# Splitting LayerNorm rows into fp16 halves as they lie and turning them by DMA, in an attention and FFN kernel

### What is the reference?

```python
xn = layernorm(x)                                  # x: [4, 512, 512]
q, k, v = split(xn @ Wqkv + bqkv, 3)               # each [4, 512, 128]
attn = softmax(q @ k.T / sqrt(128)) @ v @ Wo + bo  # per sequence
hidden = silu(xn @ gate_w.T) * (xn @ up_w.T)       # gate_w = gate_t * gate_s, [1792, 512]
ffn = hidden @ down_w.T
out = x + attn * silu(ffn)
```

### Which lines change?

The `hi` and `lo` parts are made from `xn` with rows still on the partitions: `xn_hi_rows` by ScalarE (before: the cast by VectorE, from the turned array) and `xn_lo_rows` by GpSimd. SyncE then issues a DMA transpose for each tile of 128 rows and each part, 8 for a sequence, from SBUF to SBUF in fp16. The fp32 transposes on TensorE, their evacuations on ScalarE and the casts on VectorE are gone. The transposes stand in SyncE's order among the loads of x and of the weights, and the split of sequence b+2 stands at another place in the programs of ScalarE and GpSimd. The output rows are staged in the memory of `xn_rows`, where they were in `xnT`.

```diff
@@ -101,7 +101,8 @@
 
         x_sb = sb("x_sb", [P, TT, H], F32)
         xn = sb("xn", [P, TT, H], F32)
-        xnT = sb("xnT", [P, HC, S], F32)
+        xn_rows = sb("xn_rows", [P, 2, TT, H], F16)
+        xn_hi_rows, xn_lo_rows = xn_rows[:, 0], xn_rows[:, 1]
         stats = sb("stats", [P, TT, 6], F32)
         mean_sum = sb("mean_sum", [P, TT], F32)
         mean_gap = sb("mean_gap", [P, TT], F32)
@@ -130,6 +131,7 @@
         oT_hi = sb("oT_hi", [P, S], F16)
         oT_lo = sb("oT_lo", [P, S], F16)
 
+        x_out = xn_rows[:].rearrange("p a t h -> p (a t h)").bitcast(F32).rearrange("p (t h) -> p t h", t=TT)
         gate_tanh = xn[:, 0:2, :]
         gate_act = xn[:, 2:4, :]
         hidden = qkv_f32[:, 0:2, :]
@@ -138,11 +140,10 @@
         pt_f32 = pt_sb[:].rearrange("p a j s -> p (a j s)").bitcast(F32).rearrange("p (n s) -> p n s", n=4)
         half_mix = pt_f32[:, 0:2, :]
         mixed = pt_f32[:, 2:4, :]
-        out_sb = xnT
+        out_sb = x_out
 
         psum = ctx.enter_context(nc.psum_tensor("psum", [P, 8, 512], F32))
 
-        xt_bank = lambda j: psum[:, (0, 1, 3, 2)[j], :]
         pt_bank = lambda j: psum[:, (0, 1, 4, 5)[j], :]
         QV_BANK, KO_BANK = psum[:, 2, :], psum[:, 3, :]
         row_bank = lambda t: psum[:, 4 + t, :]
@@ -183,8 +184,8 @@
 
         ln_step = sem("ln_step")
         xn_made = sem("xn_made")
-        xt_full = sem("xt_full")
-        xt_read = sem("xt_read")
+        xhi_turned = [sem(f"xhi_turned{t}") for t in range(TT)]
+        xlo_turned = [sem(f"xlo_turned{t}") for t in range(TT)]
         xhi_made = sem("xhi_made")
         xlo_made = sem("xlo_made")
         q_full = sem("q_full")
@@ -251,29 +252,40 @@
                     load_x(b, t)
 
 
+            def turn_xn(b):
+                for t in range(TT):
+                    cols = bass.ts(t, P)
+                    sp.wait_ge(xhi_made, b * TT + (t + 1))
+                    sp.dma_start_transpose(xn_hi[:, b, :, cols], xn_hi_rows[:, t, :]).then_inc(xhi_turned[t], 16)
+                    sp.wait_ge(xlo_made, b * TT + (t + 1))
+                    sp.dma_start_transpose(xn_lo[:, b, :, cols], xn_lo_rows[:, t, :]).then_inc(xlo_turned[t], 16)
+
             for t in range(TT):
                 load_x(0, t)
             for n in range(2):
                 sp.dma_start(wqkv_sb[:, bass.ts(n, HC // 2)], wqkv_rows[:, bass.ts(n, HC // 2)]).then_inc(
                     wqkv_loaded[n], 16)
             sp.dma_start(wo_sb[:], wo).then_inc(wo_loaded, 16)
+            turn_xn(0)
             reload_x(1)
             for n in range(3):
                 load_w(0, n)
             sp.dma_start(bo_row[:], bo.to_broadcast([P, H])).then_inc(rows_loaded, 16)
             sp.dma_start(half_down_s[:], down_s.to_broadcast([P, H])).then_inc(rows_loaded, 16)
             reload_x(2)
+            turn_xn(1)
             load_w(1, 0)
             load_w(1, 1)
             load_w(1, 2)
+            reload_x(3)
+            turn_xn(2)
             load_w(2, 0)
             load_w(2, 1)
-            reload_x(3)
             load_w(2, 2)
+            sp.wait_ge(xn_made, B * TT)
+            turn_xn(3)
             for n in range(3):
                 load_w(3, n)
-
-            sp.wait_ge(xn_made, B * TT)
             for t in range(TT):
                 load_x(0, t)
 
@@ -300,10 +312,12 @@
             nc.gpsimd.affine_select(out=identity[:], in_=identity[:], compare_op=ALU.not_equal, fill=1.0,
                                     base=0, pattern=[[-1, P]], channel_multiplier=1).then_inc(identity_made, 1)
 
-            def take_xn_lo(b):
-                for j in range(HC):
-                    pool.wait_ge(xhi_made, b * HC + (j + 1))
-                    nc.gpsimd.tensor_tensor(xn_lo[:, b, j, :], xnT[:, j, :], xn_hi[:, b, j, :],
+            def take_xn_lo(b, first=False):
+                for t in range(TT):
+                    pool.wait_ge(xhi_made, b * TT + (t + 1))
+                    if not first:
+                        pool.wait_ge(xlo_turned[t], b * 16)
+                    nc.gpsimd.tensor_tensor(xn_lo_rows[:, t, :], xn[:, t, :], xn_hi_rows[:, t, :],
                                             ALU.subtract).then_inc(xlo_made, 1)
 
             def take_qkv_lo(b):
@@ -318,13 +332,16 @@
                     nc.gpsimd.tensor_tensor(attn[:, b, t, :], attn[:, b, t, :], bo_row[:],
                                             ALU.add).then_inc(attn_made, 1)
 
-            take_xn_lo(0)
+            take_xn_lo(0, first=True)
+            take_xn_lo(1)
             take_qkv_lo(0)
             pool.wait_ge(rows_loaded, 32)
-            with pool.Fori(0, B - 1) as b:
-                take_xn_lo(b + 1)
+            with pool.Fori(0, B - 2) as b:
                 take_qkv_lo(b + 1)
+                take_xn_lo(b + 2)
                 add_bo(b)
+            take_qkv_lo(B - 1)
+            add_bo(B - 2)
 
             def take_hidden_lo(i, c):
                 pool.wait_ge(hi_made, i * FC + (c + 1))
@@ -341,12 +358,13 @@
 
         @block.scalar
         def _(act):
-            def evacuate_xt(b, chunks=range(HC), first=False):
-                for j in chunks:
-                    act.wait_ge(xt_full, b * HC + (j + 1))
-                    if j == 0 and not first:
-                        act.wait_ge(xlo_made, b * HC)
-                    nc.scalar.activation(xnT[:, j, :], xt_bank(j), ACT.Copy).then_inc(xt_read, 1)
+            def take_xn_hi(b, first=False):
+                for t in range(TT):
+                    act.wait_ge(xn_made, b * TT + (t + 1))
+                    if not first:
+                        act.wait_ge(xlo_made, b * TT)
+                        act.wait_ge(xhi_turned[t], b * 16)
+                    nc.scalar.activation(xn_hi_rows[:, t, :], xn[:, t, :], ACT.Copy).then_inc(xhi_made, 1)
 
             def evacuate_q(b, first=False):
                 act.wait_ge(q_full, b + 1)
@@ -434,11 +452,9 @@
             act.wait_ge(gu_scale_made, 1)
             nc.scalar.activation(qkv_hi[:, 1, 0:FC], gu_scale[:], ACT.Square,
                                  accum_out=square_parts[:, 2:3]).then_inc(squares_made, 1)
-            evacuate_xt(0, range(0, 2), first=True)
+            take_xn_hi(0, first=True)
             act.wait_ge(norm_step, NORM_STEPS)
             for n in range(3):
-                if n == 1:
-                    evacuate_xt(0, range(2, HC))
                 nc.scalar.activation(wqkv_hi[:, :, bass.ts(n, D)], wqkv_sb[:, :, bass.ts(n, D)], ACT.Copy,
                                      scale=w_scale[:, 0:1]).then_inc(wqkv_hi_made, 1)
             nc.scalar.activation(wo_hi[:], wo_sb[:], ACT.Copy, scale=w_scale[:, 1:2]).then_inc(wo_hi_made, 1)
@@ -448,9 +464,10 @@
             evacuate_k(0)
             turn_weights(0, 0)
             evacuate_v(0)
+            take_xn_hi(1)
             turn_weights(0, 1)
-            with act.Fori(0, B - 1) as b:
-                evacuate_xt(b + 1)
+
+            def attend(b, with_layernorm):
                 exponentials(b)
                 turn_weights(b, 2)
                 evacuate_q(b + 1)
@@ -459,8 +476,14 @@
                 turn_weights(b + 1, 0)
                 evacuate_o(b, KO_BANK)
                 evacuate_v(b + 1)
+                if with_layernorm:
+                    take_xn_hi(b + 2)
                 turn_weights(b + 1, 1)
                 evacuate_attn(b, row_bank)
+
+            with act.Fori(0, B - 2) as b:
+                attend(b, True)
+            attend(B - 2, False)
             turn_weights(B - 1, 2)
             exponentials(B - 1)
             act.wait_ge(w_cast, 3 * B)
@@ -531,16 +554,11 @@
             def layernorm_apply(b, first=False):
 
                 dve.wait_ge(ln_step, (b + 1) * LN_STEPS)
-                if not first:
-                    dve.wait_ge(xt_full, b * HC)
                 for t in range(TT):
+                    if not first:
+                        dve.wait_ge(xlo_made, (b - 1) * TT + (t + 1))
                     nc.vector.tensor_scalar(xn[:, t, :], x_sb[:, t, :], mean[:, t:t + 1], rstd[:, t:t + 1],
                                             ALU.subtract, ALU.mult).then_inc(xn_made, 1)
-
-            def take_xn_hi(b, chunks=range(HC)):
-                for j in chunks:
-                    dve.wait_ge(xt_read, b * HC + (j + 1))
-                    nc.vector.tensor_copy(xn_hi[:, b, j, :], xnT[:, j, :]).then_inc(xhi_made, 1)
 
             def take_qkv_hi(b, n):
                 dve.wait_ge((q_read, k_read, v_read)[n], b + 1)
@@ -602,7 +620,6 @@
                                                    in1=bo_row[:], op0=ALU.mult, op1=ALU.add).then_inc(attn_done, 1)
 
             def attend(b, with_layernorm):
-                take_xn_hi(b + 1)
                 softmax(b)
                 if with_layernorm:
                     layernorm_stats(b + 2)
@@ -676,10 +693,7 @@
             dve.wait_ge(norm_step, 2)
             nc.vector.tensor_scalar(w_scale[:], norm_inverse[:], W_SCALE, None, ALU.mult).then_inc(norm_step, 1)
```

(34 more changed lines are left out.)

### What does the profiler show before the change?

One profiled execution on the slowest core, in us unless ns is written; L12 is line 12 of the kernel. 1 busy time (PEld: TensorE's weight loads), 2 busy tenths in 40 slices (PEclk: granted clock), 3 DMA queues, 4 the chain that ended last, 5 costly groups with the idle time before them and its releaser, 6 DMA issues.

```text
span 409.3 us, 5896 instructions
## 1 busy us (share of the span) xinstructions
PE 390.3 (95%) x2078; PEld 203.6 (50%) x2078; DVE 227.5 (56%) x436; ACT 154.9 (38%) x247; POOL 111.0 (27%) x99
## 2 busy tenths in 40 slices
PE   7879969889999999999999999999999999999995
PEld 7545545446454444455444445644444564444445
DVE  4899999995754444454444444544443364444335
ACT  3554757648753333112333311133332013333201
POOL 0526254362331253100333320033332003333200
PEclk9598989999999999999999999999999999999999
DMA  6837451415000000004000001310000121000011
GB/s 207 304 146 257 166 208 47 170 53 192 2 0 0 2 0 2 26 26 150 8 2 0 2 0 51 110 43 0 0 0 0 51 89 65 0 0 0 0 51 51
DMA packets 10638, 25.37 MB, mean 62 GB/s; under 512 B 1536, under 2 KB 3072, under 8 KB 10624
## 3 DMA queue, kind: packets, MB, share of 16 engines
q1 hardware_dynamic: 10192, 25.17, 17.4%
q10 hardware_dynamic: 432, 0.02, 0.1%
HBM read 20.99 MB, written 4.19 MB: 62 GB/s over the span
## 4 chain that ended last, share of the span: by engine, by line
PE 77%; DVE 15%; issue 3%; ACT 2%; DMA 1%; SPq 1%; DVEq 0%; ACTq 0%
PE psum L754 48%; PE psum L867 24%; DVE xn L537 2%; DVE xn_hi L543 2%; PE psum L765 2%; DVE stats L492 2%; DMA wqkv_sb<-in_wqkv 1%; DVE row_max L551 1%; DVE pt_sb L589 1%; DVE rs_u L524 1%; DVE wqkv_lo L684 1%; DVE probs L564 1%; ACT xnT L349 1%; ACT probs L372 1%; PE psum L823 1%
## 5 line engine op out<-in xcount | busy, mean ns | idle before, releaser
L331 POOL TENSOR_TENSOR hid_sb<-wqkv_sb,hid_sb 128x512 f16<-128x512 f32 x56 | 64.6, 1154 | 210.9 <-ACT hid_sb L406 210.9
L628 DVE SCALAR_TENSOR_TENSOR xn<-xn,psum 128x512 f32<-128x512 f32 x56 | 38.5, 687 | 108.8 <-ACT xn L403 108.8
L867 PE MATMUL psum<-down_w,hid_sb 128*128 128x512 f16 (+1 forms) x560 | 97.6, 336 | 0.0
L754 PE MATMUL psum<-xn_hi,gate_w 128*128 (+1 forms) x224 | 84.9, 379 | 0.0
L754 PE MATMUL psum<-xn_lo,gate_w 128*128 (+1 forms) x224 | 84.9, 379 | 0.0
L754 PE MATMUL psum<-xn_hi,up_w 128*128 (+1 forms) x224 | 84.9, 379 | 0.0
L754 PE MATMUL psum<-xn_lo,up_w 128*128 (+1 forms) x224 | 84.9, 379 | 0.0
L867 PEld LDWEIGHTS psum<-down_w,hid_sb 128*128 128x128 f16 x560 | 54.8, 98 | 43.0
L406 ACT ACTIVATE hid_sb<-wqkv_sb 128x512 f16<-128x512 f32 x56 | 35.3, 630 | 86.0 <-DVE wqkv_sb L633 86.0
L403 ACT ACTIVATE xn<-psum,tanh_scale 128x512 f32<-128x512 f32 x56 | 38.5, 687 | 43.0 <-PE psum L754 43.0
L633 DVE SCALAR_TENSOR_TENSOR wqkv_sb<-xn,hid_scale,psum 128x512 f32<-128x512 f32 x56 | 41.9, 748 | 2.0
(11 more groups left out here) (112 smaller groups left out, 413.9 us busy)
## 6 DMA issues: line engine op xcount, KB each, us to landing
x_sb<-in_x SPq DMA_DIRECT2D x32, 256.0 KB, 3.4
hid_sb<-in_gate_t SPq DMA_DIRECT2D x4, 896.0 KB, 5.4
hid_sb<-in_up_t SPq DMA_DIRECT2D x4, 896.0 KB, 6.3
hid_sb<-in_down_t SPq DMA_DIRECT2D x4, 896.0 KB, 4.7
out<-xnT SPq DMA_DIRECT2D x12, 256.0 KB, 2.0
out<-xnT SPq DMA_DIRECT2D x8, 128.0 KB, 1.7
wqkv_sb<-in_wqkv SPq DMA_DIRECT2D x2, 384.0 KB, 5.5
wo_sb<-in_wo SPq DMA_DIRECT2D x1, 256.0 KB, 5.8
```

Source lines behind the costliest of these rows:

```text
L331: nc.gpsimd.tensor_tensor(hid_lo[:, c, :], hidden[:, c % 2, :], hid_hi[:, c, :], ALU.subtract).then_inc(lo_made, 1)
L628: nc.vector.scalar_tensor_tensor(out=gate_act[:, c % 2, :], in0=gate_tanh[:, c % 2, :], scalar=1.0, in1=gate_bank(c), op0=ALU.add, op1=ALU ...
L754: last = nc.tensor.matmul(out, stationary, moving, start=(n == 0), stop=(n == len(terms) - 1))
L867: last = nc.tensor.matmul(down_bank(n, lo, hi), half[:, c, bass.ts(t, P)], down_w[:, c, lo:hi], start=(c == 0 and half is hid_hi), stop=(c ...
```

### What were the times without the change?

| | before |
|---|---|
| median of 3 executions | 412.05 us (411.49 to 412.68) |
| span of the profiled execution | 409.3 us |
| TensorE matmul busy | 390.3 us, 95% |
| VectorE busy | 227.5 us, 56% |
| ScalarE busy | 154.9 us, 38% |
| GpSimd busy | 111.0 us, 27% |
| chain that ended last | TensorE 77%, VectorE 15%, issue 3%, ScalarE 2% |

### Did it help?

Slower: a run takes 4.6% more time than it did.

The changed kernel takes 430.39 us (429.85 to 431.99) against 411.8 us before, each the median of four executions, a ratio of 1.046, 95% interval 1.043 to 1.048: about 19 us slower.

A forecast was written before the change was run, and what follows sets the result against it. Before the TensorE-bound FFN, nearly always busy VectorE and a serial chain across engines set the time. Start +4 us, two turns -1.6, about +2.4, plus some queueing behind x reloads: 416 us, 8 in 10 between 408 and 434.

The forecast's parts named there:

- transposes that queue behind reloads of x: Before the FFN: transposes queue behind 1 MB reloads of x, adding some more to the sum of about +2.4 us.
- The FFN is untouched, and the time is decided before it: FFN, from about 125 us on: bound by TensorE and unchanged, so the time is decided before that.
- The 12.5 us of transposes and 13.5 us of casts overlap other work: Before the FFN: this removed work, 12.5 and 13.5 us, overlaps other work; only what stands in the serial chain counts.
- First projection near 19 us, the start +3 us: Start: last hi transpose at about 15.3 us, 3 to 4 us for issue and landing; before, projection at 16.2 us.
- GpSimd's lo split of sequence 1 ahead of its q and k parts costs 1 us more: Start: GpSimd splits xn of sequence 1 (4.9 us) before q and k of sequence 0; first row maximum another 1 us later.
- Each of two later turns 0.8 us shorter: Steady turns: row maximum 3.8 us after xn instead of 4.6, so -0.8 us for each of two turns, -1.6 in all.
- Slow transposes, 2 us or more each in a serial queue, would give over 425 us: Slower case, for the DMA transposes: at 2 us or more each in a serial queue, over 425 us.

### Why was the prediction right in direction and wrong in size?

The main cause of the 19 us is SyncE's time to issue the DMA transposes: 1.26 us each, eight in a row for a sequence, standing between `xn` and the projections, and in the start also ahead of the reload of x for sequence 1. With each transpose replaced by a plain SBUF-to-SBUF copy of the same tile (which does not turn it), order, waits and bytes kept, the issue took 0.64 us and the kernel 417.9 us instead of 430.4. With each transpose cut in two, 32 more issues made it 40.5 us slower (one execution), which is 32 times 1.27 us, and some 10 us for each sequence. The transfers themselves are not slow: 2.4 us from issue to landing for a transpose, 2.3 for a copy. The Trainium skill, "Advanced Engine Details and Errata", X-Bar Transpose (TRN2), says that "TRN2 transpose DMAs are as fast as regular DMAs"; the landing times here agree, 2.4 against 2.3 us. The issue on SyncE took 1.26 us against 0.64, and in this kernel it was the issue that counted.

The prediction forecast 416 us, 8 in 10 between 408 and 434, and gave slower 0.68. The direction was right and the measured time lies in the range, but the sum was +3 and +1 in the start and -0.8 in each of two turns, about +2.4 us, raised to +4 for transposes that queue behind reloads of x, and the loss was 18.6. Measured by the row maxima it was +5.9 in the start and +0.7, +5.4 and +7.3 in the three turns. So the start was too small, the turns had the wrong sign, and the last turn, the largest part, had no term at all.

- **The FFN is untouched, and the time is decided before it: right.** From about 145 us the two profiles show the same stretches, and the delay of the fourth row maximum, 19.3 us, is the difference of the spans, 19.4.
- **The 12.5 us of transposes and 13.5 us of casts overlap other work, so most of them is no gain: right.** TensorE lost 6.9 us of busy time and VectorE 10.6, and the time rose.
- **First projection near 19 us, the start +3 us: mis-sized.** It began at 21.96 us against 16.22, so +5.7. The step took GpSimd's 1.2 us a tile as the pace and let the third lo tile set the last hi transpose. In fact SyncE was the pace: it issued from 11.57 us without a gap, and the last hi issue, the seventh, began at 19.46. With the four hi issues put first the projection began at 17.9 us. The queueing behind reloads did not show: from the start of the last hi issue to the projection it was 2.5 us here and 2.6 in the two later turns where the projection waited.
- **GpSimd's lo split of sequence 1 ahead of its q and k parts costs 1 us more: the mechanism was right, the size was not.** The scores waited 9.5 us for GpSimd, and the first row maximum came 5.9 us late in all against +4 forecast. With GpSimd's old order put back it came at 38.3 us instead of 42.8, so the order was worth 4.5 us. The prediction left out that SyncE reloads x for sequence 1 behind the eight transposes, at 22.07 us where it was 11.04, so that the `xn` which GpSimd splits first comes late. With the hi issues put first the reload stayed at 21.98 us, and the first row maximum at 43.2, although the first projection began 4 us sooner.
- **Each of two later turns 0.8 us shorter: this step failed.** They were 0.7 us longer (sequence 0 to 1), 5.4 (1 to 2) and 7.3 (2 to 3). The step followed only the scores, through the hi casts and the attn evacuation. There the path was right and the gain too large: from the end of `xn` to the row maximum took 4.4 us, where 3.8 was forecast and 4.6 measured before. It left out the other way out of `xn`: seven issues of 1.26 us on SyncE (behind the last reload of x in the first two turns), then a landing. In the turn from 1 to 2 the projection began 10.8 us after `xn` was complete, before 5.8 us; in the last turn 10.7 us, before 4.1. TensorE, which works in order, did the turning of the probabilities only behind it.
- **Half clock was in no term of the sum.** After waiting 5.2 us for ScalarE and 2.7 us for a transfer TensorE was at 1.2 GHz: the scores took 5.1 us instead of 3.5 and the hi projections 5.15 instead of 3.46, 3.3 us in one turn. In the kernel before, the fp32 transposes of `xn` stood in just that place; there the first four score matmuls also started 0.43 us apart and the clock rose during the fifth, and one turn later all twelve started 0.22 us apart. The Trainium skill, "TensorE: Matmul & The Clock Gate", Part 1, says that a monitor of how busy the array has been sets the clock at 1.2 or 2.4 GHz; the trace agrees, with a mean granted clock of 0.66 and 0.68 in the two stretches of 15 us with the holes and 1.00 in the stretches ahead of them.
- **"Slow transposes, 2 us or more each in a serial queue, would give over 425 us": the right mechanism, with the threshold too high.** 1.26 us each was enough for 430.

The part that stays when copies stand in, 6.6 us over the kernel before, is two ties in parallel, as far as the runs tell. One is the late scores, because ScalarE evacuates attn behind the hi casts and GpSimd makes lo tiles of `xn` before the lo parts of q, k and v. The other is SyncE's order hi, lo, hi, lo, in which the last hi tile is the seventh issue. With copies, undoing the first alone gave 419.0 us against 417.9, no gain; undoing both gave 408.6, 3 us better than the kernel before, though with tiles that are not turned. Undoing the second alone with copies was not tried. With the real transposes, undoing the first alone cost 4.5 us, since the wait moved to the projections and grew from 15.8 to 39.7 us; putting the hi issues first alone gave 7.5 us. How the real transposes do with both undone was not tried, nor a reload of x issued ahead of the transposes.

### What carries over to other kernels?

Before moving work into DMAs, count the issuing engine as one more serial engine: the number of DMAs in a row times the issue time, plus one landing, from the moment the data is ready, against the slack until the first reader. Ask also what stands behind them in that engine's order, as the reload of x did here. Put the issues that the first reader needs ahead of the rest, and prefer few large transposes to many small ones, as far as the sizes tried here tell (128 x 512 and 128 x 256 cost the same to issue). When one tie is removed and the time stays, look for a second as long as it before calling the first harmless: here, with the copies, undoing the first of two alone was worth nothing, and both together some 9 us.

### What did the runs show of the hardware?

- A DMA transpose from SBUF to SBUF took SyncE 1.265 us to issue for 128 x 512 fp16 and 1.245 us for 128 x 256; a plain copy of the same 128 x 512 tile in 256-byte pieces 0.64 us, and a load of 896 KB 0.43 us.
- From issue to landing took 2.4 us (median) for transposes of either size and 2.3 us for the copies.
- In the turn from sequence 1 to 2 of the changed kernel a stop of TensorE of 5.2 us was followed by twelve matmuls 0.43 us apart, where 0.22 us is the distance at full clock, for 5.1 us, so a wait cost more than its own length.
